# Dense bf16 matmuls on constant data in the load stage of a gated cross-attention stack

## The edit

A [128, 512] bf16 tile of ones is filled by GpSimd, in front of its fills of the distance tile. TensorE multiplies it with its own first 128 columns into PSUM bank 7, which nothing reads: 12 times behind the wait for the transposed tokens, then once behind each group of five transposes of samples 1 to 7, 21 times.

```diff
+    DENSE_FIRST = 12
...
+        dense_s = sb("dense_s", [P, 4 * P], BF16)
...
+            g.memset(dense_s[:, :], 1.0).then_inc(dense_up, 1)
             g.memset(prod[:, 0:C - 1, :], PAD_D2).then_inc(pads, 1)
...
             pe.wait_ge(xt_up, 1)
+            def dense(times):
+
+                for _ in range(times):
+                    T.matmul(bank(7), dense_s[:, 0:P], dense_s[:, :], start=True, stop=True)
+
+            pe.wait_ge(dense_up, 1)
+            dense(DENSE_FIRST)
             for b in range(1, B):
                 transpose_ctx(GPB * b)
+                dense(1)
                 products(2 * b - 2)
                 if b == 1:
                     query_norms()
                 transpose_ctx(GPB * b + 1)
+                dense(1)
                 products(2 * b - 1)
                 transpose_ctx(GPB * b + 2)
+                dense(1)
```

More of the change, by code:

```diff
@@ L282, in gated_stack @@
         aa_pool = sem("aa_pool")
+        dense_up = sem("dense_up")
         sq_up = sem("sq_up")
```

## What the kernel has to compute

```python
def _pairwise_euclidean(a, b):
    aa = jnp.sum(a * a, axis=-1)[:, None]
    bb = jnp.sum(b * b, axis=-1)[None, :]
    ab = a @ b.T
    return jnp.sqrt(jnp.maximum(aa + bb - 2.0 * ab, 0.0))
# _dtw_cost(D): R[i,j] = D[i,j] + min(R[i-1,j], R[i,j-1], R[i-1,j-1])
# _backtrack(R): the cheapest path from the last cell to the first
def _align_one(small, large):
    D = _pairwise_euclidean(small, large)
    R = _dtw_cost(D)
    i_idx, j_idx, valid = _backtrack(R, T_small, T_large)
    contrib = small[i_idx] * valid[:, None].astype(small.dtype)
    return jnp.zeros((T_large, d), dtype=small.dtype).at[j_idx].add(contrib)

x = x + jnp.tanh(g_xattn[0]) * _L0_xattn_ref(ctx_1024, _layernorm(x, axis=-1))   # small = context
x = x + jnp.tanh(g_ffn[0]) * _L0_ffn_ref(...)      # soft mixture of 8 experts x 64 slots
x = x + jnp.tanh(g_xattn[1]) * _L1_xattn_ref(...)  # linear map of tokens and of the context's mean
x = x + jnp.tanh(g_ffn[1]) * _L1_ffn_ref(...)      # 8 experts, the best 2 of each token
return x
```

## Baseline

| | |
|---|---|
| time, median of 3 runs | 400.08 us |
| span of the profiled execution | 398.3 us |
| TensorE busy (matmul) | 267.0 us, 67% |
| VectorE busy | 264.0 us, 66% |
| ScalarE busy | 141.8 us, 36% |
| GpSimd busy | 88.5 us, 22% |
| chain that ended last | PE 52%, DVE 43%, ACT 2%, issue 2% |

### One profiled run, no edit

The page is one execution under the profiler, slowest core; times in us unless marked ns, Lnnn a source line. Parts: engine busy times, 40 slices in busy tenths (PEclk is TensorE's granted clock), DMA queues, the critical chain, the costliest instruction groups (busy, mean ns, idle before and its releaser), DMA issues.

```text
span 398.3 us, 4864 instructions
## 1 busy us (share of the span) xinstructions
PE 267.0 (67%) x1511; PEld 222.8 (56%) x1511; DVE 264.0 (66%) x1133; ACT 141.8 (36%) x335; POOL 88.5 (22%) x91
## 2 busy tenths in 40 slices
PE   7899999996422000000000489989999999999997
PEld 6699999896421000000000378856677777686876
DVE  7287655699999999999999989669101107233132
ACT  2455444374454533000000400047633342844340
POOL 7243320134233344544444400000000000000000
PEclk9555555555555555555555599999999999999999
DMA  7997000600000000600000000000000000000000
GB/s 172 204 202 161 2 0 2 207 7 0 2 0 0 1 0 0 210 1 1 0 1 0 1 2 0 2 0 1 2 0 2 0 2 0 2 0 2 0 0 26
DMA packets 17704, 12.06 MB, mean 30 GB/s; under 512 B 1413, under 2 KB 15502, under 8 KB 17678
## 3 DMA queue, kind: packets, MB, share of 16 engines
q1 hardware_dynamic: 17678, 11.75, 12.7%
HBM read 11.52 MB, written 0.23 MB: 29 GB/s over the span
## 4 chain that ended last, share of the span: by engine, by line
PE 52%; DVE 43%; issue 2%; ACT 2%; POOL 0%; POOLq 0%; DVEq 0%; ACTq 0%
PE ps L654 10%; DVE m_s L1060 9%; PE ps L787 8%; PE ps L871 7%; PE ps L858 6%; DVE region_w L1067 6%; PE ps L713 6%; DVE xsq_s L1106 5%; DVE region_d L1091 5%; PE ps L642 4%; PE ps L774 4%; DVE xsq_s L1117 4%; DVE region_d L1052 3%; DVE region_x L1105 3%; DVE region_w L1059 2%
## 5 line engine op out<-in xcount | busy, mean ns | idle before, releaser
L702 PE MATMUL ps<-keys_x,ones 128*100 128x344 f32 x2 | 1.4, 824 | 101.5 <-ACT keys_x L550 101.5
L702 PEld LDWEIGHTS ps<-keys_x,ones 128*100 128x100 f32 x2 | 0.4, 264 | 101.7 <-issue 101.7
L1060 DVE TENSOR_TENSOR m_s<-region_w 128x100 f32<-128x100 f32 x70 | 43.5, 622 | 0.0
L694 PE MATMUL ps<-turn,region_d 101*128 101x100 f32 x140 | 32.0, 426 | 16.5 <-ACT region_w L521 15.6
L654 PE MATMUL ps<-xt_s,region_x 128*100 128x56 f32 x240 | 42.0, 368 | 0.0
L654 PEld LDWEIGHTS ps<-xt_s,region_x 128*100 128x100 f32 x240 | 41.9, 287 | 0.0
L694 PEld LDWEIGHTS ps<-turn,region_d 101*128 101x128 f32 x140 | 30.4, 331 | 17.9 <-ACT region_w L521 16.8
L787 PEld LDWEIGHTS ps<-region_d 128*128 128x128 f32 x256 | 29.7, 191 | 11.6 <-issue 10.6
L1196 DVE COPY region_d<-ps 128x224 f32<-128x224 f32 x8 | 3.1, 387 | 45.2 <-PE ps L787 45.2
L787 PE MATMUL ps<-region_d 128*128 128x56 f32 x256 | 31.7, 277 | 0.1
L1067 DVE TENSOR_TENSOR_SCAN region_w<-m_s,region_w 128x100 f32<-128x100 f32 x70 | 29.6, 423 | 2.6 <-ACT region_w L524 2.6
(11 more groups left out here) (185 smaller groups left out, 535.9 us busy)
## 6 DMA issues: line engine op xcount, KB each, us to landing
ctx_n<-in_ctx_dram SPq DMA_DIRECT2D x7, 720.0 KB
region_x<-in_L_ffn_W_dram SPq DMA_DIRECT2D x1, 2048.0 KB, 9.3
ctx_n<-in_ctx_dram SPq DMA_DIRECT2D x3, 240.0 KB
w_s<-in_L_ffn_w_dram SPq DMA_DIRECT2D x2, 256.0 KB, 5.5
se_n<-n_L_ffn_slot_embeds_dram SPq DMA_DIRECT2D x1, 256.0 KB, 7.5
x_s<-in_x_dram SPq DMA_DIRECT2D x2, 112.0 KB
out_dram<-x_s SPq DMA_DIRECT2D x4, 56.0 KB
ctx_n<-in_ctx_dram SPq DMA_DIRECT2D x7, 30.0 KB
```

What stands on the lines that cost most here:

```text
L694: last = T.matmul(bank(n % 3)[:, (s - s0) * N:(s - s0 + 1) * N], prod[0:R, s, :], turn[0:R, :], start=True, stop=True)
L1060: v.tensor_tensor(m_s[:, s % 2, :], cost[:, s, 1:R], cost[:, s, 0:N], ALU.min).then_inc(wave_m, 1)
```

## Timing with the edit

Run time went up by 1.1%.

The changed kernel takes 402.44 us, the median of 4 runs (396.88 to 406.87), against 396.73 us (393.12 to 446.02) for the kernel before beside it. The ratio is 1.011, with a 95% interval of 1.006 to 1.016: slower by about 1%. The times of either kernel spread by up to some 50 us from one execution to the next, and the ratio compares the fast runs of each alone (396.9 and 398.5 us against 393.1 and 393.4). The profiled execution has a span of 395.1 us, where that of before had 398.3 us.

What follows compares the result with a forecast made beforehand. TensorE at half clock was taken to bound the load stage; a full clock would end it at 58 us against 72.5, and with that gain kept 400 - 14 = 386 us, range 379 to 404.

Steps and rivals of the forecast that it cites:

- The load stage's term: Load stage: the dense matmuls raise the clock at about 17 us, VectorE ends it at 58 instead of 72.5, saving 14 us.
- the clock stays up: Load stage: once risen inside the twelve dense matmuls, the clock holds, so some 55 us of half-clock work becomes 27.
- the gain is kept: Behind the load stage: time goes to VectorE's row recurrence, which the clock doesn't touch, so all 14 us stay saved.
- The strongest way to the other side: Load stage: dense matmuls too sparse, clock at 0.50, all 33 cost 14 us, 414 us; slower by over 2% given 0.12.
- half clock throughout: Load stage of the kernel before: TensorE at a granted clock of 0.50, the 1.2 GHz level, from 12.5 to 74 us.

Runs made afterwards that it cites:

- second profile: The changed kernel run again with no edit: 398.53 to 427.96 us, median 418.84 of 6; the profiled run took 407.92 us.

## Looking back

### Why the prediction was wrong

**The main cause.** The change gave the load stage the full TensorE clock and took about 17 us off it, and it moved the later soft-expert stage (hidden products, then the products that combine them) to a moment at which that stage loses its own full clock. In the profiles of one execution of each kernel, the soft-expert stage's combining products began 17.4 us earlier, and then the stage took 61.0 us where it had taken 48.2, at a granted clock of 0.50 from 265 to 292 us; by the end 14.2 us of the 17.4 were given back. With one dense matmul behind each of four hidden products of that stage, and nothing else, the changed kernel took 384.3 us (380.5 to 386.5), against 396.9 to 428.0 us without in ten runs.

**The load stage's term was right.** The load stage (context transposes and products) was forecast to save 14 us and saved 16.6. The forecast was that TensorE bounds the stage at half clock, that the clock rises inside the twelve dense matmuls at about 17 us, and that VectorE then ends the stage at 58 us. The clock rose at 16 us, the chain is VectorE's from 21 us, and the last store ended at 55.97 us instead of 72.56. Sixteen product instructions went from 2.59 to 1.37 us. That the clock stays up was right too, and the 21 single matmuls are what does it: with the twelve alone it fell back at about 36 us and the stage ended at 67.95 us.

**The step that failed was "the gain is kept".** The argument was that the row recurrence behind the load stage doesn't depend on the clock. The gain did pass the recurrence whole, 17.4 us at the first combining products. What was not asked is whether the stages behind the recurrence, whose full clock the profile of before showed without a break, hold it safely. They don't. The soft-expert stage consists of 56-column products, as the load stage does, where TensorE was full at 0.50 (60.02 of 61.5 us in the profile of before), and of hidden products whose operands fill 56 of the 128 rows. The first hidden products are the thinnest: there eight instructions take 3.10 us, where later four take 1.13 us, two products side by side on different rows; by these times two of the first four products run alone. In all four profiles that show a late fall it came 1.2 to 2.3 us behind the end of the first four. That it is their thinness that loses the clock, and not something else at that place, is shown only so far: one dense matmul behind each of them prevents the fall.

**One profile was taken for the kernel.** The time of the kernel before was given as 393 to 446 us. Its 38 runs in all lie between 385 and 446 us, with a median of 400.3; the fastest have a mean clock of 0.764, the slowest 0.639. A range that wide with the same instructions says that something comes and goes, and the profile at hand was of a run in which the late fall had not come. The sum subtracted 14 us from such a run; where the fall is kept away the changed kernel does take 384.3 us, near the 386 forecast. No profile of the kernel before shows a late fall. That its longest executions have one is inferred: with dense matmuls in the soft-expert stage alone it took 389 to 398 us in seven runs, and none of the times up to 446 was left. How long the clock stays down differs too: 27 us in the changed kernel's profile with a span of 395.1 us, 51 us in its second one of 406.1. The strongest way to the other side was placed wrongly as well: it put the danger in the load stage (dense matmuls too sparse, 414 us), where nothing went wrong.

**The rival that fell.** The full clock spent early might have used up the later one. With the four added matmuls the granted clock was 0.98 from 16 to 55 us, in the load stage, and 1.00 from 220 us to the end.

**Moment and filling both count.** Eight more of the old 128-column warming matmuls in front of the stage, a delay of 1.6 us, made the changed kernel faster, 384.9 us in the median and never above 387. Sixteen brought the fall back in four of six runs, 411.0 us. The four dense matmuls behind the hidden products, with the stage as late as with the sixteen, kept the clock in six of six, 386.0 us. So the fall isn't a matter of how much TensorE has done before, and not of the moment alone.

The moment is best counted from the clock's own rise ahead of the stage, which moves with the program: in the profile of before it rose at 229.6 us, in the changed kernel's at 214.0. The six profiles without added work among the four hidden products give:

| kernel | first of the four, us after the clock's rise | late fall |
|---|---|---|
| changed, with the twelve alone | 46.3 | yes |
| changed, second profile | 46.3 | yes |
| changed, first profile | 46.9 | yes |
| changed, eight more warming matmuls | 47.9 | no |
| before | 48.7 | no |
| changed, sixteen more warming matmuls | 49.2 | yes |

So of the 17.4 us by which the change moved the stage, 1.8 us were against the clock's rise (48.7 to 46.9). With a dense matmul behind each of the four they began at 46.0 to 48.0 us in four profiles, and there was no fall. That the change moved the stage from a mostly good moment to a bad one fits all this; by their times 22 of the 38 runs of before had no late fall (402.3 us and less), and all ten of the changed kernel had one. Six profiles are too few to say where a bad stretch begins and ends, and four of the five runs with the twelve alone took 395 us and so had no fall.

**What the change is worth.** With the late stage held by dense matmuls in both kernels, it took 387.4 us in the median with the load stage's dense matmuls and 397.0 without: 9.6 us. Three of the seven runs without took only 389.3 to 389.8 us, four 397.0 to 397.5. This is less than 17 because the old load stage has a full clock for a part of its time in some executions (from 20 to 33 us in the profile of the kernel without, a run of 397.5 us whose last store ended at 66.3 us; that the 389 us runs had it for longer is a guess, as none was profiled). The forecast had taken half clock throughout, as in its one profile, for the rule.

The Trainium skill (TensorE: Matmul & The Clock Gate, HAM oscillation) puts the loss of a full clock down to pauses of TensorE. Here the trace differs: from 262 to 266 us TensorE was busy for 3.86 of 4 us when the clock fell, and in the changed kernel's second profile it stayed at 0.50 over 50 us without a pause. The Trainium skill (TensorE: Matmul & The Clock Gate, Part 3, The mechanism) says that matmuls on different row groups overlap. The trace agrees: two hidden products on different halves of the rows take 1.13 us, one alone took 1.12.

### What to carry to other kernels

In this kernel the full TensorE clock in a stage of short and half-filled products hung on the moment at which the stage ran, as long as nothing dense stood among them; a change of time ahead of such a stage, a gain too, can take its clock away. When one part is made faster, read the granted clock of every later stage, and compare several executions, not one profile. When the times of one kernel spread by 5% and more, find out first what comes and goes, and fix that: here four matmuls, at a cost of 2.2 us, brought the median from 407.4 us (ten runs) to 384.3 (six).

### What the runs showed of the hardware that was not expected

- Work added to the critical path made a kernel faster by the delay alone: 1.6 us more ahead of the stage gave 384.9 us where the changed kernel had 396.9 to 428.0.
- TensorE at full occupation did not raise its clock: 50.00 us busy of 50 at 0.50 in the soft-expert stage. In the load stage of the changed kernel it rose 3 us into a run of 512-column bf16 matmuls (13.0 to 16.0 us).
- A full clock was lost without a pause of TensorE (busy for 3.86 of the 4 us around the fall in the changed kernel's first profile). In the four profiles with such a fall it came 1.2 to 2.3 us behind four products with 56 of 128 rows filled, and the clock was back after 27, 51, 51 and 99 us.
- A dense matmul set between two half-filled products also parts a pair that would have run side by side: four of them cost 2.2 us, not the 0.9 of their own columns.
